# Order of the key tiles in the second query chunk of a differential attention: 0, 7, 1, 6, 2, 5, 3, 4 in place of 0 to 7

**Profile.** One profiled execution on the slowest core, in us unless ns is written; L12 is line 12 of the kernel. 1 busy time (PEld: TensorE's weight loads), 2 busy tenths in 40 slices (PEclk: granted clock), 3 DMA queues, 4 the chain that ended last, 5 costly groups with the idle time before them and its releaser, 6 DMA issues.

```text
span 445.6 us, 6834 instructions; the slowest of 8 cores (441.5 to 445.6 us)
## 1 busy us (share of the span) xinstructions
PE 397.2 (89%) x2433; PEld 194.5 (44%) x2433; DVE 293.0 (66%) x562; ACT 196.0 (44%) x400; POOL 142.1 (32%) x189
## 2 busy tenths in 40 slices
PE   0979999996999999999999999999969979999715
PEld 0435555443444334445345344434335435468302
DVE  3799998763866576964458369275766434564894
ACT  4352553475666564464434433736521222217032
POOL 3045766433445321310220232121233210131444
PEclk9999999999999999999999999999979989999958
DMA  6717543399973753133020030020031000000002
GB/s 215 232 37 207 144 118 96 84 187 172 163 169 93 176 165 57 50 103 76 1 66 7 1 72 24 31 65 1 2 102 40 1 0 1 0 2 1 0 0 94
DMA packets 33409, 34.06 MB, mean 76 GB/s; under 512 B 5856, under 2 KB 24288, under 8 KB 33376
## 3 DMA queue, kind: packets, MB, share of 16 engines
q1 hardware_dynamic: 33376, 33.64, 30.1%
HBM read 27.33 MB, written 6.29 MB: 75 GB/s over the span
## 4 chain that ended last, share of the span: by engine, by line
PE 72%; DVE 12%; DMA 5%; ACT 4%; SPq 3%; issue 2%; POOL 1%; POOLq 0%; ACTq 0%; DVEq 0%
PE bank L664 13%; PE bank L763 9%; PE bank L747 9%; PE bank L705 7%; PE bank L571 7%; PE bank L646 6%; PE bank L719 5%; PE bank L582 3%; DMA shared<-in_x 3%; PE bank L694 3%; PE bank L771 2%; PE bank L671 2%; DMA attend_sb<-qk_scratch 2%; DVE small L1232 2%; PE bank L754 2%
## 5 line engine op out<-in xcount | busy, mean ns | idle before, releaser
L897 ACT ACTIVATE attend_sb<-bank 128x512 f32<-128x512 f32 (+1 forms) x192 | 83.7, 491 | 97.0 <-PE bank L648 54.7
L664 PE MATMUL bank<-attend_sb,v_all 128*64 128x512 f32 (+3 forms) x384 | 83.5, 515 | 0.0
L646 PE MATMUL bank<-attend_sb 128*128 128x512 f16 (+1 forms) x192 | 52.1, 332 | 3.2 <-DMA attend_sb<-qk_scratch 1.5
L1492 POOL TENSOR_TENSOR small<-small,eps 128x1 f32<-128x1 f32 x32 | 8.3, 259 | 120.1 <-DVE small L1234 119.8
L571 PE MATMUL bank<-shared 128*128 128x512 f16 x192 | 43.5, 385 | 0.0
L646 PEld LDWEIGHTS bank<-attend_sb 128*128 128x128 f16 x192 | 17.9, 98 | 36.9 <-ACT attend_sb L897 22.8
L1482 POOL TENSOR_TENSOR head_fac<-head_var,half 128x4 f32<-128x4 f32 x16 | 17.9, 1116 | 50.7 <-DVE head_var L1190 50.5
L747 PE MATMUL bank<-shared 128*128 128x512 f16 x144 | 32.1, 379 | 0.2 <-DVE shared L1219 0.2
L763 PE MATMUL bank<-shared 128*128 128x512 f16 x144 | 32.1, 379 | 0.1
L664 PEld LDWEIGHTS bank<-attend_sb,v_all 128*64 128x64 f32 x384 | 19.2, 136 | 25.3 <-issue 21.1
L571 PEld LDWEIGHTS bank<-shared 128*128 128x128 f16 x192 | 19.1, 99 | 21.8 <-issue 1.3
(11 more groups left out here) (192 smaller groups left out, 727.2 us busy)
## 6 DMA issues: line engine op xcount, KB each, us to landing
attend_sb<-qk_scratch SPq DMA_DIRECT2D x160, 64.0 KB, 2.9
shared<-in_ctx SPq DMA_DIRECT2D x16, 256.0 KB, 6.2
qk_scratch<-shared SPq DMA_DIRECT2D x16, 256.0 KB, 4.7
shared<-in_x SPq DMA_DIRECT2D x14, 256.0 KB, 4.5
shared<-in_L_xattn_W_t SPq DMA_DIRECT2D x4, 512.0 KB, 5.0
out<-shared SPq DMA_DIRECT2D x6, 256.0 KB, 2.1
attend_sb<-in_L_attn_Wq_t SPq DMA_DIRECT2D x2, 512.0 KB, 7.1
attend_sb<-in_L_attn_Wk_t SPq DMA_DIRECT2D x2, 512.0 KB, 9.8
```

Of the source, the lines that this page charges most:

```text
L646: last = pe.matmul(s_ps(n)[:, q0:CHUNK], key, qk[:, 0, m, q0:CHUNK], start=True, stop=not diagonal(p, j))
L664: last = pe.matmul(o_ps(p)[m * VD:(m + 1) * VD, q0:CHUNK], v_all[:, j, h * VD:(h + 1) * VD], probs_of(p, j, m), start=(j == 0), stop=(j == ...
L897: act.activation(probs_of(p, j, m), s_ps(n)[:, span(p, j):CHUNK], ACT.Exp, scale=MAP_SCALE).then_inc(expd, 1)
```

**Starting point.**

- time, median of 3 runs: 446.26 us (445.97 to 446.71)
- profiled execution, its own time: 447.35 us
- its span, slowest core (cores 441.5 to 445.6): 445.6 us
- TensorE matmul busy: 397.2 us (89%)
- VectorE busy: 293.0 us (66%)
- ScalarE busy: 196.0 us (44%)
- GpSimd busy: 142.1 us (32%)
- share of TensorE in the chain that ended last: 72%
- exponentials, L897, 192: 83.7 us, 491 ns each
- value products, L664, 384: 83.5 us
- scores, L646, 192: 52.1 us

**Task.**

```python
q, k = rope(rmsnorm(x @ Wq.T)), rope(rmsnorm(x @ Wk.T))     # 16 maps of 32 channels
v = x @ Wv.T                                                # 8 heads of 64 channels
scores = where(causal, q @ k.T / sqrt(32), -inf)
attn = softmax(scores).reshape(B, 8, 2, T, T)
attn = attn[:, :, 0] - lam * attn[:, :, 1]                  # differential attention
x = x + (layernorm(attn @ v) * (1 - LAMBDA_INIT)) @ Wproj.T
x = x + cross_attention_block(layernorm(x), ctx)            # projection-free scores, softmax, FFN, two layernorms
x = x + int8_product(layernorm(x), rhs)
```

**Modification.** In the second chunk the j-th slot of a head takes key tile KEY_ORDER[1][j]. Widths, masks, keys and values follow the tile; slots, rings, banks and semaphores keep counting by j.

```diff
+KEY_ORDER = ((0, 1, 2, 3), (0, 7, 1, 6, 2, 5, 3, 4))
+
+def key_tile(p, j):
+    return KEY_ORDER[p // HEADS][j]
...
         def span(p, j):
-            return max(j * P - p // HEADS * CHUNK, 0)
+            return max(key_tile(p, j) * P - p // HEADS * CHUNK, 0)
 
         def diagonal(p, j):
-            return j >= key_tiles(p) - CT
+            return key_tile(p, j) >= key_tiles(p) - CT
...
                 q0 = span(p, j)
-                block_ = 1 if j // CT == p // HEADS else 2
-                key = qk[:, block_, m, j % CT * P:(j % CT + 1) * P]
+                k = key_tile(p, j)
+                block_ = 1 if k // CT == p // HEADS else 2
+                key = qk[:, block_, m, k % CT * P:(k % CT + 1) * P]
...
-                    last = pe.matmul(o_ps(p)[m * VD:(m + 1) * VD, q0:CHUNK], v_all[:, j, h * VD:(h + 1) * VD],
+                    last = pe.matmul(o_ps(p)[m * VD:(m + 1) * VD, q0:CHUNK], v_all[:, key_tile(p, j), h * VD:(h + 1) * VD],
                                      probs_of(p, j, m), start=(j == 0), stop=(j == key_tiles(p) - 1))
```

**Predicted.** TensorE was taken to set the pace, with no work removed or added. 446.26 us plus 0.9 us (0.7 from waits for exponentials, 0.2 from moved slot borders) gave 447.2 us, range 444.9 to 449.4.

**Effect.** Change in run time: +1.0%.

The changed kernel takes 451.6 us against 446.4 us (medians of 4 runs each); on the runs that can be compared the ratio is 1.0102, with a 95% interval of 1.0079 to 1.0126, so 1.0% slower, some 4.6 us. (One run of the changed kernel, at 469 us, in which two cores had a granted clock of 0.91, is left out of the ratio.) The forecast was 447.2 us with a range up to 449.4 us.

A forecast was written before the change was run, and what follows sets the result against it.

The forecast's parts named there:

- both effects that the forecast named: Second chunk: TensorE waits for exponentials where wide scores meet narrow products, +0.7 us; slot borders moved against stage chains, +0.2 us.
- What bounds the kernel there: In the stretch where the change acts, TensorE sets the pace; the change keeps all its columns in another order.
- Full-width scores beside 128-wide products: First slot of each head before, third after: next scores start after 1.08 us instead of about 0.8, losing 0.27 us.
- Which slots are free of other work: Loss only in unfilled slots: 88 before; 42, 58, 90 after, plus 36 and 44 at 0.1 us each; sum +0.7 us.
- Moved slot borders against the chains: Borders move up to some 0.9 us against VectorE and ScalarE chains between tile stages; no sign from rows, 0.2 us added.
- The strongest way to the faster side: Second chunk's heads: two low-half waits, 2.1 us, close and nothing new opens, giving 444.9 us; chance of faster 0.24.

**Why the prediction was wrong.**

The forecast was a loss of 0.9 us, 0.7 us of it from exponentials and 0.2 us from the stages of the normal tiles, and a time of at most 449.4 us; the kernel became 1.0% slower, 451.6 us against 446.4 us. The direction was right, and both effects that the forecast named are there; the second had been given no sign, and both sizes were too small.

The main cause of the outcome: the new order keeps TensorE's work and adds waits to it, 4.14 us between the first scores of the second chunk and the last turn of a head output (186.4 to 190.5 us, equal on all eight cores within 0.05 us). With every exponential of the chunk cut to a quarter the two orders still differ by 2.41 us. So 1.7 us go with the length of exponentials that full-width scores leave exposed beside narrower value products, and 2.4 us come from slot borders that moved against work of VectorE and ScalarE between two stages of the normal tiles (the first four query tiles, whose later stages fill the same slots). By the trace of the full kernels the shares are 2.4 and 1.7 us. The two ways of counting differ because a wait for exponentials hides a wait for VectorE that would follow it: with the short exponentials the stages' part of the difference grows by 0.36 us in the fourth slot of head 2 (slot 43), 0.43 at slot 61, 0.32 at 48 and 0.20 at 38, and falls by 0.47 at 62.

Point by point:

- **What bounds the kernel there: TensorE.** Right. Its columns are the same and the loss is made of its waits.
- **Full-width scores beside 128-wide products cost 0.27 us a slot.** Wrong size, 0.48 us. The forecast took the late start of the first scores in the trace of before (1.08 us from start to start instead of an estimated 0.81). The value products between them need 0.37 us and not some 0.3, so this wait was 0.17 us. The row of the next scores held the larger part: the two scores that started there took 0.88 us where a pair takes 0.60, because the second map waited 0.27 us for its own exponential. Together the mismatch cost 0.44 us before as well, and 0.48 us in the new place.
- **Which slots are free of other work.** In part wrong. The free fifth slots 36 and 44 were priced at 0.1 us each and cost 0.20 and 0.22 us. Slots 60 and 68 were taken for filled, since the table names a step there, but that step has nothing on TensorE, and they cost 0.22 us each. The seventh slots 78 and 86, full-width scores beside 384-wide products, were not counted and cost 0.33 and 0.16 us. (All of these waits fall in the slot behind.) The sum by the trace is +2.4 us against the +0.7 us of the forecast.
- **Moved slot borders against the chains have no sign, 0.2 us.** It measured 1.7 us in the full kernel and 2.4 us with short exponentials. Counted in the full kernel it is as large a miss as that of the exponentials (1.5 against 1.7 us), counted by the cut the larger one (2.2 against 1.0 us). There was a way to see part of it. A place where a stage already waits has no slack; slots 72 to 74, the first three of head 6, hold 0.4 us less work with the new order, and the stage behind them already waited 1.09 us.
- **The strongest way to the faster side, the waits for the low halves close.** They grew instead: TensorE's waits for low halves of turned tiles, which VectorE makes, went from 2.1 to 3.0 us in the waits view.

How the border moves turn into waits is plain at slot 75, in which the turn (transpose) of tile 1's integers comes. From the last matmul of tile 1's down product in slot 71 to that turn:

| order of the key tiles | slots 72 to 74, us | wait in slot 75, us | product to turn, us |
|---|---|---|---|
| 0 to 7 | 11.16 | 1.09 | 14.00 |
| 0, 7, 1, 6, 2, 5, 3, 4 | 10.75 | 1.59 | 13.99 |
| 0, 7, 1, 2, 3, 4, 5, 6 | 10.33 | 1.92 | 13.99 |
| 0, 1, 2, 3, 7, 6, 5, 4 | 11.60 | 0.66 | 14.01 |

The last column moves by 0.02 us at most: it is VectorE's time. VectorE is busy nearly all through it, which the windows view shows, before and after (us, then busy of PE, PEld, DVE, ACT, POOL, clock, DMA share, GB/s):

```profile
262.30:275.70 13.40, 12.39 (x60) 4.79 (x58) 12.81 (x26) 5.73 (x11) 5.37 (x6) 1.00 0.23 57
```

```profile
265.00:278.50 13.50, 12.05 (x64) 5.04 (x62) 12.88 (x26) 4.78 (x11) 5.36 (x6) 1.00 0.20 53
```

and TensorE's turn comes at the end of it, before and after:

```profile
273.76 1.08 PE L664 MATMUL bank<-attend_sb,v_all 128*64 128x512 f32 x4
275.85 0.38 PE L694 MATMUL bank<-ident,shared 128*128 128x128 f16 x4 [1.02 <-DVE shared L1219]
```

```profile
275.97 1.08 PE L673 MATMUL bank<-attend_sb,v_all 128*64 128x512 f32 x4
278.57 0.38 PE L703 MATMUL bank<-ident,shared 128*128 128x128 f16 x4 [1.52 <-DVE shared L1228]
```

Over a whole kernel VectorE is 66% busy, in these 13.4 us 96%. Here the stage waits for VectorE's whole queue and not for a chain of its own: when this turn was put one slot later, together with three stages of tile 3, the product that stood behind it waited 1.5 us in its place, and the stretch grew by 2.5 us instead of shrinking.

Both the turn and that product wait for the same VectorE instruction, the low halves of tile 2. ScalarE had done its part for them 2 us before, by 273.04 us, but in VectorE's list the integers of tile 1 stand ahead of them. Before:

```profile
272.46 0.58 ACT L921 ACTIVATE shared<-bank 128x512 f16<-128x512 f32 x1
275.02 0.68 DVE L1219 TENSOR_TENSOR shared<-bank,shared 128x512 f16<-128x512 f32 x1
```

Whether the low halves ahead of the integers would shorten this wait is not measured.

What is shown and what is not: that 1.7 us go with the exponentials is shown by cutting them, though the cut also leaves ScalarE more time for the stages, and the two are not parted. That the rest needs no mismatch of full and 128-wide tiles is shown by the order 0, 1, 2, 3, 7, 6, 5, 4, which takes 2.66 us more than before, some 2.0 us of it the stages'. That each of the other waits is a fixed span of VectorE or ScalarE is shown in four orders for slot 75 alone; for slots 34, 61, 62, 82 and 84 it is read from where the waits are. The attempt to undo the stages' share by putting four stages a slot later missed, so that share is not shown by removal; one slot later the low halves of tile 3 came behind 2.5 us of VectorE's work for tile 2, and the up product there waited 2.4 us.

**What to carry to other kernels.**

Reordering equal work inside a tuned software pipeline is not free: pair the width of what one engine produces in a slot with what the other has to do meanwhile, and check each free slot of its own. Before moving borders, list the stages that already wait, or that stand behind a stretch in which another engine is busy nearly all the time (VectorE 96% here); what is taken from TensorE's work ahead of them can come back whole as a wait, as at slot 75 in four orders. And count waits from start to start, not from drawn busy time.

**What was not expected of the hardware.**

- The profile's busy time of TensorE hides waits of up to some 0.3 us per matmul (0.31 us at the second scores of slot 43, the drawn tail and a gap of 0.15 us that bears no mark): of 4.14 us of added waits the waits view showed 2.0 us.
- The instruction timing is repeatable to a degree that makes small effects readable: 186.36 to 186.39 us on eight cores, and the wait at slot 75 with one order is 1.59 us both in the changed kernel and with the short exponentials, at a granted clock of 1.00.
- Waits of different cause replace each other: taking 0.48 us of waits for exponentials away at slot 43 brought 0.37 us of wait for VectorE in the same slot.
